# Six weight products of four attention blocks, from four-pass products to three one-pass products of split operands

### What is the reference?

```python
def _sparse_attention(x, src, dst, wq, bq, wk, bk, wv, bv, wo, bo):
    q = (x @ wq + bq).reshape(N, H, Dh) * Dh ** (-0.5)
    k = (x @ wk + bk).reshape(N, H, Dh)
    v = (x @ wv + bv).reshape(N, H, Dh)
    ...
    return out.reshape(N, D) @ wo + bo
...
for i in range(NUM_BLOCKS):
    y = _cond_layer_norm(x, cond, s1_w[i], s1_b[i], b1_w[i], b1_b[i])
    y = _sparse_attention(y, src, dst, wq[i], bq[i], wk[i], bk[i], wv[i], bv[i], wo[i], bo[i])
    x = x + y
    y = _cond_layer_norm(x, cond, s2_w[i], s2_b[i], b2_w[i], b2_b[i])
    y = jax.nn.relu(y @ m_w1[i] + m_b1[i]) @ m_w2[i] + m_b2[i]
    x = x + y
```

### What does the change do?

Each of the six products becomes three f32r products (high by high, low by high, high by low), accumulated in PSUM. Per block ScalarE rounds each weight to its high part and GpSimd subtracts that from the whole weight for its low part. The parts lie in buffers that are free at the time: the tile of `wo`, `probT`, `agg`, `KT`, and one new tile, `spare`. The transposed rows are kept as a high part (ScalarE) and a low part (VectorE, from PSUM), in two sets that the pairs of `back` use in turn; attention rows and hidden rows are split likewise. The modulation of the next pair moves behind the keys, its transposes go between the two tiles of the values. The loads of `wo` and `m_w2` move to later points.

```diff
--- before.py
+++ after.py
...
+        spare = sb("spare", [128, KC, D], F32R)
+        wo_raw, wo_split = twice("wo", [128, KC, D])
+        w1_raw, w1_split = twice("m_w1", [128, KC, D])
+        area, area_split = twice("area", [128, 3 * KC * D])
+        prob_rows, wv_split = twice("probT", [128, 2 * NT * P])
...
+        raw = {"wk": third(area, 0), "wq": third(area, 1), "wv": third(area, 2), "wo": wo_raw[:, :, :], "m_w1": w1_raw[:, :, :],
+               "m_w2": third(keep.agg, 1)}
+        low = {"wk": third(area_split, 0), "wq": third(area_split, 1), "wv": third(area_split, 2), "wo": wo_split[:, :, :],
+               "m_w1": w1_split[:, :, :], "m_w2": third(keep.agg_split, 1)}
+        high = {"wk": spare[:, :, :], "wq": wo_split[:, :, :], "wv": third(wv_split, 0), "wo": spare[:, :, :],
+                "m_w1": third(keep.agg_split, 0), "m_w2": third(in_KT, 0)}
+        ORDER = ("wk", "wq", "wv", "wo", "m_w1", "m_w2")
+        zT_a = ((zT[:, :, :], hT[:, :, :]), (by_chunks(in_q[:, 0, :]), by_chunks(in_q[:, 1, :])))
+        zT_m = (zT[:, :, :], by_chunks(in_q[:, 0, :]))
+        hT_parts = (hT[:, :, :], by_chunks(in_q[:, 1, :]))
...
                 sp.dma_start(rows["m_b2"][:, :], a["L1_gnn_m_b2"][bass.ds(blk, 1), :].broadcast_to([P, D])).then_inc(w_in["mlp"], 16)
                 load_cond("cond2", blk, 2 * blk + 1, w_in["cond_m"])
-                with sp.Fori(0, PAIRS) as i:
+
...
+                sp.wait_ge(s_Q, H + c0 + NT)
+                sp.sem_inc(gate_sp, 1)
+                logs(0, 1)
+                load(raw["wo"], "wo", blk, w_in["wo"])
...
+                sp.wait_ge(s_qc, H + c0 + NT)
+                load(raw["m_w2"], "m_w2", blk, w_in["m_w2"])
...
+            def rest_of(name, blk):
+                pool.wait_ge(s_high, nth(blk, name))
+                pool.tensor_tensor(low[name], raw[name], high[name].bitcast(F32), ALU.subtract).then_inc(s_low, 1)
...
+                powers(0)
+                between()
+                biases(0)
+                with pool.Fori(1, PAIRS) as i:
+                    powers(i)
+                    biases(i)
...
+                stage("a", rows["bo"], blk, c0, rest_of_q_and_v)
...
+                rest_of_queries(0)
+                rest_of("wo", blk)
+                with pool.Fori(1, PAIRS) as i:
+                    rest_of_queries(i)
+                rest_of("m_w1", blk)
...
+                stage("m", rows["m_b2"], blk, c0, lambda: rest_of("m_w2", blk))
...
+            def round_weight(name, blk):
+                act.activation(high[name], raw[name], ACT.Copy).then_inc(s_high, 1)
...
+                act.wait_ge(s_wo, H + c0)
+                act.wait_ge(s_O, H + HEADS * c0)
+                round_weight("wk", blk)
                 conds(0)
-                turned_a(0)
+                round_weight("wq", blk)
+                round_weight("wv", blk)
+                act.wait_ge(s_m2, H + c0)
+                turned_a(0, 0)
...
+                            if last and u == 1 and h == 1:
+                                act.wait_ge(s_qc, H + c0 + NT)
+                                round_weight("m_w1", blk)
+                            if last and u == 1 and h == 3:
+                                act.wait_ge(s_S, H + HEADS * (c0 + NT))
+                                act.wait_ge(w_in["m_w2"], 16 * blk + 16)
+                                round_weight("m_w2", blk)
...
+                            if first and u == 0 and h == 3:
+                                act.wait_ge(w_in["wo"], 16 * blk + 16)
+                                round_weight("wo", blk)
...
+                        act.wait_ge(s_hl, H + c0 + 2 * i + half - 1)
+                        for to, done in ((h_whole, s_hw), (hT_parts[0], s_he)):
+                            for f in range(2):
+                                ins = act.activation(to[:, 2 * half + f, :], pair_half[:, half, f * W2P:(f + 1) * W2P], ACT.Relu,
+                                                     bias=cols[:, 2, 2 * half + f:2 * half + f + 1])
+                            ins.then_inc(done, 1)
...
+            TERMS = ((0, 0), (1, 0), (0, 1))
+
+            def halves(name, source, half, done, low_ready=None):
+                weight = (high[name], low[name])
                 for h in range(2):
                     head = 2 * half + h
+                    for mine, other in TERMS:
+                        if other and low_ready and half == 0 and h == 0:
+                            low_ready()
+                        for k in range(KC):
+                            mm = pe.matmul(pair_half[:, half, h * W2P:(h + 1) * W2P], weight[mine][:, k, head * 128:(head + 1) * 128],
+                                           source[other][:, k, :], start=(k + mine + other == 0), stop=(k == KC - 1 and other == 1))
+                mm.then_inc(done, 1)
+
+            def rows_of(source, name, u, done, low_ready=None):
+                weight = (high[name], low[name])
+                for mine, other in TERMS:
+                    if other and low_ready and u == 0:
+                        low_ready()
                     for k in range(KC):
-                        mm = pe.matmul(pair_half[:, half, h * W2P:(h + 1) * W2P], weight[:, k, head * 128:(head + 1) * 128],
-                                       zT[:, k, :], start=(k == 0), stop=(k == KC - 1))
-                mm.then_inc(done, 1)
-
-            def rows_of(source, weight, u, done):
-                for k in range(KC):
-                    mm = pe.matmul(pair_row[0:P, u, :], source[:, k, u * P:(u + 1) * P], weight[:, k, :], start=(k == 0), stop=(k == KC - 1))
+                        mm = pe.matmul(pair_row[0:P, u, :], source[other][:, k, u * P:(u + 1) * P], weight[mine][:, k, :],
+                                       start=(k + mine + other == 0), stop=(k == KC - 1 and other == 1))
                 mm.then_inc(done, 1)
...
+                def back(i, more, parity):
+                    source = zT_a[parity]
+                    pe.wait_ge(s_low, nth(blk, "wk"))
                     pe.wait_ge(st["a", "zT"], H + c0 + 2 * i + 2)
                     for half in range(2):
                         pe.wait_ge(s_Qe, H + c0 + 2 * i + half - 1)
-                        halves(w["wk"], half, s_K)
+                        halves("wk", source, half, s_K, lambda: pe.wait_ge(st["a", "low"], H + c0 + 2 * i + 2))
+                    if more:
+                        modulation("a", c0, i + 1)
+                    pe.wait_ge(s_low, nth(blk, "wq"))
                     for half in range(2):
                         pe.wait_ge(s_Ke, H + c0 + 2 * i + half + 1)
-                        halves(w["wq"], half, s_Q)
+                        halves("wq", source, half, s_Q)
                     if not more:
                         scores(0, 0, 0)
+                    pe.wait_ge(s_low, nth(blk, "wv"))
                     for u in range(2):
                         pe.wait_ge(s_Ve, H + c0 + 2 * i + u - 1)
-                        rows_of(zT, w["wv"], u, s_V)
-                    if more:
-                        transposes("a", c0, i + 1)
+                        rows_of(source, "wv", u, s_V)
+                        if more and u == 0:
+                            transposes("a", c0, i + 1)
...
                             if h == 3 and not (first and u == 0):
+                                if first:
+                                    pe.wait_ge(s_low, nth(blk, "wo"))
                                 project(c)
...
+                    pe.wait_ge(s_aTl, H + c)
+                    for other, mine in TERMS:
+                        for k in range(KC):
+                            mm = pe.matmul(rest[0:P, :], (attT, attT_low)[mine][:, k, :], (high["wo"], low["wo"])[other][:, k, :],
+                                           start=(k + mine + other == 0), stop=(k == KC - 1 and mine == 1))
                     mm.then_inc(s_wo, 1)
...
+                    pe.wait_ge(s_low, nth(blk, "m_w1"))
                     for half in range(2):
                         pe.wait_ge(s_he, H + c0 + 2 * i + half - 1)
-                        halves(w["m_w1"], half, s_h)
+                        halves("m_w1", zT_m, half, s_h, lambda: pe.wait_ge(st["m", "low"], H + c0 + 2 * i + 2))
                     if more:
                         transposes("m", c0, i + 1)
+                    pe.wait_ge(s_low, nth(blk, "m_w2"))
                     pe.wait_ge(s_he, H + c0 + 2 * i + 2)
                     pe.wait_ge(s_x, H + c0 + NT)
                     for u in range(2):
                         pe.wait_ge(s_x2, H + c0 + 2 * i + u - 1)
-                        rows_of(hT, w["m_w2"], u, s_m2)
+                        rows_of(hT_parts, "m_w2", u, s_m2, lambda: pe.wait_ge(s_hl, H + c0 + 2 * i + 2))
...
+            def turn_low(kind, used, c0, parts):
+                def stage(i, parity):
+                    dve.wait_ge(st[kind, "zT"], H + c0 + 2 * i + 2)
+                    dve.wait_ge(used, H + c0 + 2 * i)
```

(155 more changed lines are left out.)

27 lines of the change are left out of this document (10 added, 17 removed).

### Where does the old version spend its time?

One profiled execution on the slowest core, in us unless ns is written; L12 is line 12 of the kernel. 1 busy time (PEld: TensorE's weight loads), 2 busy tenths in 40 slices (PEclk: granted clock), 3 DMA queues, 4 the chain that ended last, 5 costly groups with the idle time before them and its releaser, 6 DMA issues. The chain is left out here.

```text
span 3939.0 us, 52785 instructions
## 1 busy us (share of the span) xinstructions
PE 3187.3 (81%) x16620; PEld 2358.5 (60%) x16621; DVE 2009.8 (51%) x3656; ACT 1290.4 (33%) x1583; POOL 1091.8 (28%) x965
## 2 busy tenths in 40 slices
PE   4649999999888665720999989999899998999753
PEld 2336666666678323410688767887678866887422
DVE  2146666566577353654456544655355644565413
ACT  0156777776711321212123211332123311232210
POOL 0087877777300223440100111001110011001122
PEclk9879999999988867855999999999999999999867
DMA  3254444444120014434000100001000010000035
GB/s 89 78 158 128 128 118 125 121 120 123 50 78 0 29 45 134 122 98 137 3 33 26 56 28 13 26 26 50 27 20 30 15 55 22 33 26 33 22 105 163
DMA packets 169314, 265.45 MB, mean 67 GB/s; under 512 B 71590, under 2 KB 85192, under 8 KB 169205
## 3 DMA queue, kind: packets, MB, share of 16 engines
q1 hardware_dynamic: 66547, 145.14, 11.0%
q0 software_dynamic: 90880, 106.08, 9.7%
q10 hardware_dynamic: 11778, 12.84, 1.1%
HBM read 209.58 MB, written 53.99 MB: 67 GB/s over the span
## 5 line engine op out<-in xcount | busy, mean ns | idle before, releaser
L533 PE MATMUL p_B<-w,hid 128*125 128x512 f32 x1920 | 486.0, 409 | 40.6 <-DVE self_in L591 40.5
L533 PEld LDWEIGHTS p_B<-w,hid 128*125 128x125 f32 x1920 | 359.5, 189 | 158.3 <-DVE self_in L591 45.6
L1754 ACT ACTIVATE b_area<-b_area,b_neg 125x1250 f32<-125x1250 f32 x160 | 214.0, 1337 | 668.8 <-DVE b_neg L2061 668.8
L1921 PEld LDWEIGHTS b_bank<-self_in,b_probT 125*125 125x125 f32 x3200 | 365.3, 188 | 17.8 <-issue 17.4
L1921 PE MATMUL b_bank<-self_in,b_probT 125*125 125x128 f32 x3200 | 375.8, 273 | 0.0
L2058 DVE CUSTOM_DVE_ANT_0 b_area<-b_bank,b_area 125x1250 f32<-125x1250 f32 x160 | 233.4, 1459 | 207.8 <-PE b_bank L1884 185.5
L1884 PE MATMUL b_bank<-b_KT,b_q_parts 128*125 128x512 f32 (+1 forms) x1440 | 322.4, 369 | 15.6 <-DVE b_top L2058 15.6
L1698 POOL TENSOR_TENSOR b_q_parts<-agg,b_q_parts 128x500 fp32r<-128x500 f32 x40 | 46.4, 1160 | 865.9 <-ACT b_q_parts L1749 865.9
L1842 PE MATMUL b_bank<-b_zT,b_area 128*128 128x250 f32 x1280 | 280.6, 380 | 4.9 <-ACT b_zT L1719 4.9
L473 POOL DMA_INDIRECT xn<-ends_rows,idx_src x160 | 232.9, 1456 | 136.4 <-issue 71.2
L1884 PEld LDWEIGHTS b_bank<-b_KT,b_q_parts 128*125 128x125 f32 x1440 | 236.3, 190 | 57.5 <-DVE b_top L2058 17.1
(11 more groups left out here) (329 smaller groups left out, 5661.5 us busy)
## 6 DMA issues: line engine op xcount, KB each, us to landing
b_area<-log_counts SPq DMA_DIRECT2D x40, 610.4 KB
f_w<-in_L_ffn_w ACTq DMA_DIRECT2D x24, 512.0 KB
f_rows<-expert_rows SPq DMA_DIRECT2D x27, 392.0 KB
expert_results<-f_result SPq DMA_DIRECT2D x27, 392.0 KB
attr<-in_attr_T SPq DMA_DIRECT2D x80, 125.0 KB, 2.7
expert_rows<-no_rows SPq DMA_DIRECT2D x40, 206.0 KB
b_m_w<-in_L_gnn_m_w SPq DMA_DIRECT2D x8, 1024.0 KB
log_counts<-log_pairs SPq DMA_DIRECT2D x10, 610.4 KB
```

What stands on the lines that cost most here:

```text
L533: mm = pe.matmul(pB[:, j % BANKS, :], hid[:, 1 - u, mine, k, j * P:(j + 1) * P], w2[:, other, k, :], start=(k + mine + other == 0), stop=( ...
L1754: act.activation(prob[:, h % 2, :], prob[:, h % 2, :], ACT.Exp, bias=neg[:, h % 2, :], accum_out=den[:, h % 2, :]).then_inc(s_P, 1)
L1921: mm = pe.matmul(att_sum[:, h * DH:(h + 1) * DH], probT[:, h % 2, t, :], V[:, t * D + h * DH:t * D + (h + 1) * DH], start=(t == 0), stop=( ...
```

### How long did it take before?

| what | value |
|---|---|
| profiled execution, its own time | 3940.7 us |
| its span in the trace | 3939.0 us |
| TensorE matmul busy | 3187.3 us (81%), 16,620 instructions |
| TensorE weight load busy | 2358.5 us (60%) |
| VectorE busy | 2009.8 us (51%) |
| ScalarE busy | 1290.4 us (33%) |
| GpSimd busy | 1091.8 us (28%) |
| mean granted TensorE clock | 0.907 |

### Faster or slower?

Change in run time: -3.0%.

The changed kernel takes 3831.59 us (median of four runs, 3825.94 to 3833.66) against 3949.64 us for the kernel before in the same comparison: a ratio of 0.9697, 95% interval 0.9679 to 0.9715, or 118 us less. The profiled executions differ by 114.7 us of span.

A forecast was written before the change was run, and what follows sets the result against it. TensorE was taken to bound the three changed stages; 80 us (keys, queries, values) + 18 (`wo`) + 12 (node network) - 28 (splits) = 82 us net gain, so 3867 us, 8 in 10 between 3815 and 3915.

The forecast's parts named there:

- The price of a product: Keys, queries, values: one-pass products cost 0.12 us at 250 columns, 0.25 at 512; three make 0.36 and 0.75.
- the slower end that was feared: 250-column products, held by their weights' load, take 0.19 us: 140 us lost over 20 pairs, about 4045 us; slower: 0.09.
- The order: Keys, queries, values: the modulation hides behind the keys, saving 1.2 us of wait in each of 20 pairs.
- The node network: VectorE's 8.2 us chain fills the first product's time; of TensorE's 1.9 us per pair, 0.6 is kept, 12 us.
- The passage to the node network: There GpSimd's in-order queue holds up the normalisation behind `m_w1`'s split; splits are charged 7 us per block, 28 us.
- The other half of the charge: ScalarE's rounding of weights delays exponents; part of the 7 us per block charged for the splits, with no size of its own.

### Why was the prediction right, and which term was too small?

The measured 3831.59 us lies in the range of 3815 to 3915 us and is faster, as forecast, but 35 us under the 3867 us held likeliest: 82 us were expected and 118 came.

The main cause is that a weight product in three one-pass f32r products holds TensorE for a shorter time than one in plain f32, in a stage where TensorE hardly waits. With whole f32 products and the new order alone, a pair of keys, queries and values took 22.18 us; with the split products it takes 18.57, before the change 23.86. That is 1.68 us from the order and then 3.61 from the products. The prices of single products give the same: 32 products of 250 columns fall from 0.42 to 0.35 us and 8 of 512 from 0.86 to 0.69, which makes 3.6 us. With the order alone the whole kernel took 0.9933 of the time before, 28 us less, and the stage 114.75 us per block; the split products take that to 97.13, 70 us over four blocks. The reverse cut agrees: with split products in the old order the kernel took 0.9822 of the time before, against 0.9697 for the whole change, and the stage 106.97 us, 13 less than before.

**The price of a product.** The prediction took 0.12 us for a one-pass product of 250 columns, scaled from 512; the trace has 0.1175. That step was right, and it rules out the slower end that was feared, 0.19 us by the load of weights. For 512 columns it took 0.25 us, from a stretch of 9.01 us with 36 products in another stage. That length counts in the tail of the last product and, at its start, the rest of a whole f32 product ahead of the row. The weight loads of the other 35 products show the pace in the kernel before:

```profile
503.66 8.16 PEld L533 LDWEIGHTS p_B<-w,hid 128*125 128x125 f32 x35 [0.24 <-issue]
511.87 0.59 PEld L545 LDWEIGHTS p_A<-ident,xn 125*128 125x128 f32 x4
```

From 503.66 to 511.87 they are 0.235 us each, and in the changed products 0.231. This is the mis-sized term: 12 such products make up each tile of the values, of `wo` and of the network's second product; with 40 tiles of each, 120 x 12 x 0.019 us is by estimate 27 of the 36 us by which the gain was forecast too small. The Trainium skill, "TensorE: Matmul & The Clock Gate", section "Back-to-back issue gap", gives N/2.4 + 2.5 ns for an isolated matmul at full clock, an estimate of 216 ns here, and 131 ns at 512 columns for a sustained row; the trace has 231 ns in a row, and it decides.

**The order.** That the modulation hides behind the keys was right. The prediction put down 1.2 us for each of 20 pairs, 24 us, though the 1.43 us stand in only 16 of them, those with a next pair. With whole f32 products the order alone took 1.68 us off a period and 5.2 us off the stage per block, some 20 us in all. With split products it is worth 39 us (106.97 against 97.13 us per block), above all because the wait that it hides had grown from 1.43 to 2.45 us by VectorE's subtraction.

**The node network.** That VectorE's chain takes over there was right. It takes 8.2 us from the last added rows to the end of the modulation, before and after; the pair's period fell from 15.9 to 14.6 us rather than by the 1.9 us put down as TensorE's saving. The 1.3 us are what the second product gives (16 records at 0.43 us, then 24 at 0.231), for it stands between the end of that chain and the next rows to add; what the first product saves is hidden beside the chain. Leaving a pass out of the first product even made the kernel slower, 0.9739 of the time before against 0.9697. The estimate of 0.6 us per pair was low: 1.3 came, and 24 x 0.019 = 0.46 us of the difference is the smaller price at 512 columns.

**The passage to the node network.** The prediction charged 7 us per block for splitting the weights. The scores' stage shows some 5: ten tiles gain 0.64 us each, yet the stage gains 1.1 us. Its mechanism was only partly right. GpSimd's queue does hold the power that VectorE's normalisation waits for, but TensorE's wait there grew by 1.8 us only (3.16 to 4.97). Another 1.5 us is the last tile's product by `wo`, which waits for VectorE's low part (1.21 to 2.66), and 1.5 more its slower run at a granted clock of 0.53. Putting the power ahead of the split of `m_w1` gained nothing (0.9710 of the time before), since one of VectorE's normalisations then took 4.71 us instead of 0.55 beside GpSimd's subtraction. The other half of the charge, ScalarE's rounding that delays exponents, doesn't show at this place: the exponents there stood waiting 7.89 us for VectorE. Elsewhere no run takes it apart.

### What carries over to other kernels?

Price a product by the distance between starts in a long row of its own kind, at each width that will be used, and not by the length of one record, of a whole stretch or by the number of passes: three one-pass products in place of one plain f32 product gave a sixth (250 columns) to a fifth (512) here. The four passes in the title are in no row; a plain product stands there as two records. Where TensorE never waits, its work is time; where another engine's chain sets the pace, taking more work off it gained nothing here and went with a lower clock. Before moving a wait by reordering a queue, look at what will then run beside it.

### What did the hardware show unexpectedly?

GpSimd held up VectorE. With the power ahead of the split, a normalisation of 125x512 took 0.55 us alone and 4.71 us beside GpSimd's subtraction of 128x2048 (4.49 us). In the changed kernel the timeline has the same on a single column, at the second split:

```profile
2210.41 4.57 POOL L1719 TENSOR_TENSOR agg_split<-agg,b_KT 128x2048 fp32r<-128x2048 f32 x1 [11.59 <-ACT b_KT L1797]
...
2210.87 4.13 DVE L2214 SCALAR_TENSOR_TENSOR b_inv<-b_top,b_inv 125x1 f32<-125x1 f32 x1
```

The same instruction took 0.16 us some 3 us earlier, and here it ends with GpSimd's. Not every instruction is held: during the first split, of 4.51 us, a statistics instruction of VectorE on 125x512, wholly beside it, took its usual 0.68 us. The Trainium skill, "SBUF — State Buffer", section "Who interferes with whom", says that VectorE and GpSimd share a pair of ports as an exclusive lock, for which an instruction of VectorE in a two-port mode, or with two inputs in SBUF, contends with GpSimd, and that the one issued first keeps it while the other blocks. Both traces agree, with 4.71 and 4.13 us behind a subtraction that started first; in which mode the normalisation ran, no trace shows.

With less work TensorE was slower, by its clock. Waits of 2.41 us per pair, in place of 0.56 and 0.68, went with a granted clock of 0.80 in place of 1.00: four products of 512 columns took 1.85 and 1.70 us from start to start, the pace of the lower of the clock's two levels (1.2 and 2.4 GHz), against 0.92 to 1.01 us at the upper one. The length of the wait alone doesn't settle it: with the split products in the old order, the same wait of 2.45 us came with a granted clock of 1.00 in one pair and of 0.93 in the next, and no run shows why.
